# One plain fp32 product in two 64-column tiles in place of three products of rounded halves

## What was changed

All products of rounded halves become one fp32 product, issued as two tiles of 64 output partitions each; so do the folds, the transposes of probabilities and of attention's outputs, and the gate product, whose contraction is padded with zeros to 128. All rounding and subtracting steps are dropped, and with them the buffers of halves. The experts' weights have four buffers of their own, and the first four chunks are loaded before attention. LoRA's tiles are padded to 128 partitions by memsets that precede its loads.

```diff
-            def three(dst, lhs, rhs, contraction, **more):
-                n = 0
+            def halves(dst, lhs, rhs, contraction):
                 for at in contraction:
-                    for a, b in ((0, 0), (0, 1), (1, 0)):
-                        n += 1
-                        last = pe.matmul(dst, lhs(a, at), rhs(b, at), start=n == 1,
-                                         stop=n == 3 * len(contraction), **more)
+                    for c in range(2):
+                        rows = slice(64 * c, 64 * c + 64)
+                        last = pe.matmul(dst[rows], lhs(at)[:, rows], rhs(at),
+                                         start=at == contraction[0], stop=at == contraction[-1])
                 return last
...
             def lora(of, loaded, part, m):
...
                 for k in range(KD):
-                    last = pe.matmul(of[0][:, k * 256:k * 256 + 256],
-                                     lora_c[:, m * 256 + k * 128:m * 256 + k * 128 + 128],
-                                     lora_p[:, m * 256:m * 256 + 256], start=True, stop=True)
+                    last = halves(of[0][:, k * 256:k * 256 + 256],
+                                  lambda _: lora_c[:, at + k * 128:at + k * 128 + 128],
+                                  lambda _: lora_p[:, part, at:at + 256], range(1))
...
             def project(of, slot, t):
...
-                three(of[0], lambda a, k: w_parts[a][:, slot, k, col:col + 128],
-                      lambda b, k: t_parts[b][:, k, half * 512:half * 512 + 512], range(KD)) \
+                halves(of[0], lambda k: w_raw[:, slot, k, col:col + 128],
+                       lambda k: h_t[:, k, half * 512:half * 512 + 512], range(KD)) \
                     .then_inc(filled, 1)
...
                     if kind == "T":
...
-                            last = pe.transpose(unit_bank("T", n, not at)[:, b * 128:b * 128 + 128],
-                                                probs[:, n % 2, b * 128:b * 128 + 128], id_sb[:, :])
+                            last = halves(unit_bank("T", n, not at)[:, b * 128:b * 128 + 128],
+                                          lambda _: probs[:, n % 2, b * 128:b * 128 + 128],
+                                          lambda _: id_sb[:, :], range(1))
...
-            def up(c, slot, half):
+            def up(c, s, loads, half):
...
-                    last = three(bank[2 + 2 * slot + m][:, :],
-                                 lambda a, k: w_parts[a][:, slot, 0, m * 256 + k * 128:
-                                                         m * 256 + k * 128 + 128],
-                                 lambda b, k: t_parts[b][:, k, cols], range(KD))
+                    last = halves(bank[2 + 2 * (s % 2) + m],
+                                  lambda k: up_sb[:, s, m * 256 + k * 128:m * 256 + k * 128 + 128],
+                                  lambda k: h2_t[:, k, cols], range(KD))
...
-                return pe.matmul(bank[6 + slot][:, :], w_hi[0:GK, slot, 0, 512:UPW],
-                                 gate_t[:, half], start=True, stop=True)
+                halves(bank[6 + s % 2], lambda _: up_sb[:, s, 512:UPW],
+                       lambda _: gate_t[:, cols], range(1)).then_inc(gated, 1)
...
                 for b in range(4):
-                    dst = bank[b // 2][:, (b % 2) * 256:(b % 2) * 256 + 256]
-                    for a, w in ((0, 0), (0, 1), (1, 0)):
-                        last = pe.matmul(dst, o_parts[a][:, slot, b * 128:b * 128 + 128],
-                                         wo_parts[w][:, slot, 0], start=False, stop=True,
-                                         skip_group_check=True)
+                    for t in range(2):
+                        rows = slice(64 * t, 64 * t + 64)
+                        at = b * 128 + 64 * t
+                        last = pe.matmul(bank[b // 2][rows, (b % 2) * 256:(b % 2) * 256 + 256],
+                                         probs[:, s % 2, at:at + 64], down_sb[:, s],
+                                         start=False, stop=True, skip_group_check=True)
```

More of the change, by code:

```diff
@@ L19 @@
 SHARED = 3
-GK = 2 * E + 1
+GK = E + 1
 UPW = 5 * 128
@@ L108, in build @@
         w_raw = sb("w_raw", [128, 2, KD, PW])
[L109 to L115, removed]
+        lora_p = sb("lora_p", [128, 2, 4 * D])
+        lora_c = sb("lora_c", [128, 4 * D])
         wo_raw = sb("wo_raw", [128, 2, 2, D])
-        wo_hi = sb("wo_hi", [128, 2, 2, D], f32r)
-        wo_lo = sb("wo_lo", [128, 2, 2, D], f32r)
+        up_sb = sb("up_sb", [128, 4, UPW])
+        down_sb = sb("down_sb", [128, 4, D])
+        gate_t = sb("gate_t", [128, T])
         q_t = sb("q_t", [128, 2, 2, T])
@@ L222, in build @@
         rot_a_done, rot_b_done, rotated = sem("rot_a_done"), sem("rot_b_done"), sem("rotated")
[L223 to L230, removed]
-            sem("logits"), sem("lg_done"), sem("lg_exp"), sem("gating"), sem("gates_done"),
[L232 to L238, removed]
+        wo_gated = sem("wo_gated")
+        res_done, z_done, z_turned, z_kept = (
+            sem("res_done"), sem("z_done"), sem("z_turned"), sem("z_kept"))
+        logits, lg_done, lg_exp, gating, gates_done, g_turned, gates_kept = (
+            sem("logits"), sem("lg_done"), sem("lg_exp"), sem("gating"), sem("gates_done"),
+            sem("g_turned"), sem("gates_kept"))
+        up_done, gated, silu_done, mul_done, act_done = (
+            sem("up_done"), sem("gated"), sem("silu_done"), sem("mul_done"), sem("act_done"))
         down_done, y_scaled, y_done, stored = (
@@ L320, in move_values, with load_up, load_down @@
                 sp.dma_start(v_off[64:128, slot, :], v_sb[0:64, slot, :]).then_inc(v_moved[slot], 16)
-            load_lora(0)
+            sp.wait_ge(padded, 2)
+            def load_up(c, s):
+                sp.dma_start(up_sb[:, s], w_up[bass.ds(c, 1)].rearrange("o p n -> (o p) n")) \
+                    .then_inc(ld_up[s], 16)
+            def load_down(c, s):
+                sp.dma_start(down_sb[:, s], w_down[bass.ds(c, 1)].rearrange("o p n -> (o p) n")) \
+                    .then_inc(ld_down[s], 16)
+            load_lora(0, 0)
             sp.dma_start(wm_sb[:, :, 3 * D:5 * D], w_mod[:, :, 3 * D:5 * D]).then_inc(ld_mod_b, 16)
@@ L338, in _ @@
             sp.dma_start(mask_sb[:, :, :], mask).then_inc(ld_mask, 16)
-            sp.wait_ge(lora_lo, 2)
-            load_lora(2)
+            for s in range(4):
+                load_up(s, s)
+                load_down(s, s)
+            sp.wait_ge(filled, 3)
+            load_lora(2, 0)
             _, kept, _, value, _ = ahead("V", 3)
@@ L348, in step @@
                 if "G" in kinds:
-                    sp.wait_ge(lora_lo, p + 3)
-                    load_lora(p + 3)
-                    sp.wait_ge(w_lo_done, p * 3 + 3)
+                    sp.wait_ge(filled, p * FILLS + FILLS_AHEAD)
                     load_pair(p + 2, slot)
-                    sp.wait_ge(wo_lo_done, p + 1)
-                    load_wo(p + 2, slot)
+                    load_lora(p + 3, 1 - slot)
                 if "V" in kinds:
@@ L359, in step @@
                     move_values(1 - slot)
+                if "G" in kinds:
+                    sp.wait_ge(w_ready, p * 4 + 4)
+                    load_wo(p + 2, slot)
             steps(sp, PE_STEP, [], step)
[L363 to L375, removed]
             def next_chunk(n, c, s):
-                sp.wait_ge(up_w_lo, n - 3)
+                sp.wait_ge(up_done, n - 3)
                 load_up(c, s)
-                sp.wait_ge(down_w_lo, n - 3)
+                sp.wait_ge(down_done, n - 3)
                 load_down(c, s)
@@ L421, in rotate_b @@
                 pool.wait_ge(rot_b_done, count)
[L423 to L432, removed]
             pool.wait_ge(mod_ready, 3)
@@ L508, in _ @@
             act.sem_inc(o_kept, 1)
-            def split_lora_hi(n, used):
-                act.wait_ge(ld_lora, n * 16 + 16)
-                if used is not None:
-                    act.wait_ge(filled, used)
-                act.activation(lora_p[:, :], lora_raw[:, :], ACT.Copy).then_inc(lora_hi, 1)
+            act.sem_inc(ot_kept, 1)
             act.wait_ge(ld_c, 16)
@@ L601, in _ @@
                     keep_values(ahead(kind, n), n, 0)
-            for m in range(3):
-                hi_of_weights(ahead("G1", m), 1, m)
-            hi_of_wo(1, 0)
-            split_lora_hi(2, FILLS_AHEAD)
             def root_after(half):
@@ L644, in step @@
                         keep_values(fill(p, at[kind, n]), n, 1 - slot)
-                    if kind == "PH":
-                        hi_of_wo(p + 2, 1 - slot)
-                    if kind == "GH":
-                        hi_of_weights(fill(p, at["G", n]), slot, n)
-                    if kind == "GR":
-                        last_one = max(j for e, j in at.items() if e[0] in "GP")
-                        split_lora_hi(p + 3, fill(p, last_one)[4])
                     if kind == "E":
@@ L704, in _ @@
                 silu(c, c)
```

(210 more changed lines are left out.)

190 lines of the change are left out of this document (38 added, 152 removed), and 15 rows, old and new, of tables (ACT_STEP, DVE_STEP).

## The program it belongs to

```python
h = layernorm(x) * (1 + ca) + sa
x = x + ga * attention(h)          # rmsnorm, then Q, K, V with LoRA, 16 heads of 128, rope,
                                   # causal window of 64 keys, output projection with LoRA, + h
h = layernorm(x) * (1 + cb) + sb
x = x + gb * experts(h)            # softmax router, best 2 of 8 experts of 176, and a shared one of 352

def lora_proj(h, Wb, A, Bm, scale):
    return h @ Wb.T + h @ A.T @ Bm.T * scale
# an expert: silu(h @ w1) * (h @ w3) @ w2
```

## Where the time went without the edit

| | |
|---|---|
| time, median of 3 runs | 530.14 us (528.26 to 530.6) |
| span of the profiled execution | 528.1 us |
| PE busy | 463.4 us (88%), 3295 instructions |
| DVE busy | 385.5 us (73%) |
| POOL busy | 320.2 us (61%) |
| ACT busy | 291.9 us (55%) |
| chain that ended last | PE 46%, DVE 23%, POOL 14%, issue 10%, ACT 3%, DMA 2% |

### Its profile

The page is one execution under the profiler, slowest core; times in us unless marked ns, Lnnn a source line. Parts: engine busy times, 40 slices in busy tenths (PEclk is TensorE's granted clock), DMA queues, the critical chain, the costliest instruction groups (busy, mean ns, idle before and its releaser), DMA issues.

```text
span 528.1 us, 9827 instructions
## 1 busy us (share of the span) xinstructions
PE 463.4 (88%) x3295; PEld 385.8 (73%) x3297; DVE 385.5 (73%) x530; ACT 291.9 (55%) x768; POOL 320.2 (61%) x226
## 2 busy tenths in 40 slices
PE   2786589999999998998999998977699999999995
PEld 0674478877877887887887877856587777877874
DVE  2999987897897897897897897755555434454443
ACT  3663376656756656756656656475474444444441
POOL 2345676796796796796796797710134455445531
PEclk9979679999999999999999999999779999999999
DMA  8910330150150150150150120160021322332311
GB/s 256 313 57 1 74 110 2 27 161 0 27 158 0 26 158 0 25 159 0 23 160 0 23 53 2 27 187 2 26 71 48 123 81 97 104 87 88 104 50 40
DMA packets 17320, 38.95 MB, mean 74 GB/s; under 512 B 2384, under 2 KB 8656, under 8 KB 16784
## 3 DMA queue, kind: packets, MB, share of 16 engines
q1 hardware_dynamic: 17040, 38.26, 25.0%
q10 hardware_dynamic: 256, 0.39, 0.3%
HBM read 29.73 MB, written 1.05 MB: 58 GB/s over the span
## 4 chain that ended last, share of the span: by engine, by line
PE 46%; DVE 23%; POOL 14%; issue 10%; ACT 3%; DMA 2%; DVEq 1%; POOLq 0%; SPq 0%; ACTq 0%
PE bank L1108 29%; PE bank L1339 8%; POOL rot_b L419 5%; POOL rot_b L416 5%; DVE k_t L819 4%; DVE rot_a L812 3%; DVE q_t L819 3%; POOL w_lo L272 3%; DVE probs L949 2%; PE bank L1324 2%; POOL wo_lo L406 2%; PE bank L1239 2%; DMA lora_raw<-in_lora_pairs 2%; DVE w_raw L796 2%; PE bank L1248 1%
## 5 line engine op out<-in xcount | busy, mean ns | idle before, releaser
L1108 PE MATMUL bank<-hi_t,w_hi 128*128 128x512 f32 x240 | 102.1, 426 | 15.4 <-POOL w_lo L272 5.5
L416 POOL TENSOR_TENSOR rot_b<-qk_raw,sin_sb 64x512 f32<-64x512 f32 x60 | 90.0, 1499 | 29.9 <-DVE k_t L819 16.4
L1108 PE MATMUL bank<-lo_t,w_hi 128*128 128x512 f32 x240 | 97.5, 406 | 0.0
L1108 PE MATMUL bank<-hi_t,w_lo 128*128 128x512 f32 x240 | 97.1, 405 | 0.0
L419 POOL TENSOR_TENSOR rot_b<-qk_raw,sin_sb 64x512 f32<-64x512 f32 x60 | 93.0, 1550 | 4.7
L473 POOL TENSOR_TENSOR w_lo<-w_raw,w_hi 128x640 fp32r<-128x640 f32 x28 | 44.0, 1573 | 79.9 <-ACT w_hi L631 79.7
L655 ACT ACTIVATE probs<-probs,neg_max 128x128 f32<-128x128 f32 x128 | 49.7, 393 | 54.6 <-DVE neg_max L952 54.6
L812 DVE TENSOR_TENSOR rot_a<-qk_raw,cos_sb 128x512 f32<-128x512 f32 x64 | 78.0, 1228 | 1.4
L1108 PEld LDWEIGHTS bank<-hi_t,w_hi 128*128 128x128 f32 x240 | 47.4, 197 | 29.9 <-issue 15.1
L563 ACT ACTIVATE qk_raw<-bank 128x512 f32<-128x512 f32 x64 | 38.1, 595 | 31.8 <-PE bank L1108 23.2
L1108 PEld LDWEIGHTS bank<-hi_t,w_lo 128*128 128x128 f32 x240 | 47.1, 196 | 10.9
(11 more groups left out here) (152 smaller groups left out, 1229.7 us busy)
## 6 DMA issues: line engine op xcount, KB each, us to landing
w_raw<-in_w_up SPq DMA_DIRECT2D x28, 320.0 KB, 2.9
w_raw<-in_w_qkv SPq DMA_DIRECT2D x8, 768.0 KB, 6.9
v_off<-v_sb SPq DMA_DIRECT2D x8, 512.0 KB, 6.0
v_off<-v_sb SPq DMA_DIRECT2D x8, 448.0 KB, 4.0
wo_raw<-in_w_down SPq DMA_DIRECT2D x28, 128.0 KB, 2.0
lora_raw<-in_lora_pairs SPq DMA_DIRECT2D x9, 384.0 KB, 5.4
wo_raw<-in_w_o SPq DMA_DIRECT2D x8, 256.0 KB, 6.2
x_sb<-in_x SPq DMA_DIRECT2D x1, 1024.0 KB, 7.6
```

Of the source, the lines that this page charges most:

```text
L416: pool.tensor_tensor(out=rot_b[0:64, i % 2], in0=qk_raw[64:128, i % 4], in1=sin_sb[64:128, cols], op=ALU.mult).then_inc(rot_b_half, 1)
L1108: last = pe.matmul(dst, lhs(a, at), rhs(b, at), start=n == 1, stop=n == 3 * len(contraction), **more)
```

## On the chip

The edit cost 12.3% of the run time.

The changed kernel takes 594.67 us (median of 4 runs, 594.35 to 596.03) where the kernel before takes 529.91 us beside it: ratio 1.1235, 95% interval 1.1213 to 1.1257. It is 12% slower.

The account below looks back on a forecast made before the run. The prediction took TensorE to bound the kernel where the change acts. It summed about 530 + 56 (pairs) + 39 (chunks) - 16 (start and router) = 609 us and predicted 608 us, range 585 to 628.

Parts of the forecast that it names:

- TensorE's longer products: In pairs and chunks: TensorE sets the pace and fp32 products take longer, about +8.2 us per pair and +1.4 per chunk.
- The price per column: All fp32 products: 512 columns cost 0.85 us, as the scores do, against 0.69 us for three split products.
- The way to a faster kernel: Scores' 0.213 us is mostly fixed cost per instruction; longer products stream faster, chunks 4.2 us, total near 500 us; faster 0.06.
- The pairs: Attention pairs: +10.5 us of products less some 2.3 us of idle time filled, about +8.2 each, +56 over seven.
- 10.5 us of added products: Per pair on TensorE: projections +2.6, values and output products +2.3, folds +2.4, transposes +3.2 us.
- The chunks: Experts' chunks: up +0.66, down +0.29, gate +0.43, together +1.4 us on 4.80 us, times 28: +39 us.
- the term of the down product: In each chunk of the experts: the down product takes 0.29 us longer.
- Start and router: Kernel start and router's stretch: conversions they wait for go, about -16 us, partly repaid by slower products there.

## Afterwards

### Why the prediction was right, and where it was off

The forecast was slower, 608 us in a range of 585 to 628; measured were 594.67 us, against 529.91 us before. The direction and its cause were right. That the time lies in the range is in part luck, as the end of this section shows. Point by point:

**That TensorE's longer products decide.** Right. The main cause of the outcome is that TensorE, already the fullest engine, takes 0.86 us for 512 columns of plain fp32 where the three fp32r products took 0.69 us, and the same 0.86 us for four transposed blocks or a fold, which had taken 0.4 to 0.5 and 0.24 us. With the splitting dropped but TensorE's old products kept, on constant operands, the kernel took 484.92 us; with the fp32 products it takes 594.67 us. The products cost 110 us, of which 10.5 us are two stops told of below, and all the rest of the change (no splitting, padded contractions, other buffers) returned 45. The Trainium skill, "FP8 and Floating Point Precision", section "TensorE Precision Notes", says that true fp32 takes 4 passes through the array. The trace agrees: 0.86 us against 0.229 us for one fp32r product of 512 columns is a ratio of 3.75.

**The price per column, read from the scores.** Right. The price was read from the scores of the kernel before, fp32 products in two 64-column tiles and only 128 columns long. They gave 0.213 us for 128 full-width columns, so 0.85 us for 512, and 0.86 us was measured at 128, 256 and 512 columns alike. The way to a faster kernel that was held against it, a fixed cost in the short products that long ones would spread, was not found. Nor do the two tiles cost anything: as one tile of 128 columns a projection took 1.71 us, the same.

**The pairs: +8.2 us each forecast, +5.4 us measured.** This step failed, in one term. Of the 10.5 us of added products, I let only 2.3 us be filled from idle time, reading 2.7 us as all that TensorE had idle. By an estimate it had 5.1 us that streamed nothing: 39.65 us less the 34.5 us left when the forecast's 10.5 is taken from the 45.0 us that a pair takes now. With the splitting dropped and TensorE's old products kept, a pair takes 37.06 us, so 2.6 us of them went with the splitting: TensorE's idle time fell from 2.7 to 0.65 us. Of those 2.7 us the trace of the kernel before puts 1.4 down to low halves that came late and 1.3 to the adding of folds on VectorE, which also did part of the splitting. Of the other 2.5 us, 0.65 are the waits left in that run, and the remaining 1.9, by this estimate, lie in the change between 128- and 64-column tiles, which the kernel before makes around its scores and its products with values. No run measured that in the kernel before itself, but two show it in the changed one: when its fp32 products were issued as one 128-column tile each, a pair took 47.2 us in place of 45.0, and with the transposes alone at 128 columns, the product behind each took 0.15 us longer. The change uses 64-column tiles throughout the pairs and so pays no switch. These switches hide in a busy time, because the records of matmuls carry a tail that covers the gap. The Trainium skill, "TensorEngine Tiling (Array Packing)", section "Key Properties", says that a change of tiling mode drains TensorE; the traces agree that a change costs time, with 0.10 to 0.16 us at each in these runs.

**Not foreseen: the turns of the loop.** At two turns TensorE stops for 3.5 and 3.4 us, and the scores behind run at half pace (3.44 us against 1.75; the mean granted clock of that pair is 0.97, so some of it ran at the 1.2 GHz level). Together that is 10.5 us, 16% of the 66.1 us between the profiled spans. A turn of the changed loop, which is two pairs, has some 970 matmul and as many weight-load records. In its second and its third turn the queue of instructions moved nine packets each. With the transposes put back as transposes of 128 columns a turn has some 770 of each, with one 128-column tile per product some 610, in the kernel before some 630: in the second and third turn of these three that queue moved no packet, and none of them stopped. So the changed kernel alone fetches its loop anew at each turn. That the stop is the wait for this fetch is inferred; no run changed the loop alone. The Trainium skill, "Runtime: NRT & Kernel Launch", section "Instruction fetch mechanics", says that a taken branch whose target isn't in the current window of two pages waits for a fetch, and gives TensorE room for 2048 instructions, refilled in blocks of 256. The traces fit the room, not a window of two such blocks: a turn of some 1550 records fetched nothing, and one of some 1940, beside its waits and branches, did. In the prediction this term stood at nothing.

**The chunks: +1.4 us each forecast, +1.22 us measured.** The price was right, the term of the down product was mis-sized. The sum gave it +0.29 us, as if its twelve products had taken 1.42 us; the chain of the kernel before has 1.63 us for them and that of the changed kernel 1.73, so +0.10. The 0.2 us between lie behind the gate product, in one of two gaps around it in the kernel before: its weight load came 0.35 us after the one before it had ended, and the next another 0.25 us after. These gaps aren't waits for low halves: the program has no wait ahead of the gate product, and the halves that the down product needs were done before the gate product began. With TensorE's old products, but the gate product padded from 17 to 128 rows of contraction, they were gone and a chunk took 4.41 us in place of 4.80. That the 17 rows make them is likely but not shown alone.

**Start and router: -16 us forecast.** Too much. The first scores come 6.8 us earlier, the last pair gains 0.7 us, and the router's stretch some 3 us: about -10.

The misses of the pairs (32 us without the turns, for 56) and of the chunks (34, for 39) were in part made up by the turns (10.5, for nothing) and the start (-10, for -16). The total was nearer than its terms, and that is luck: without the stops at the turns, which no step foresaw, the time would have been about 584 us, just below the range.

### What to carry to other kernels

Before rounding work is traded for an exact product, compare columns on the engine that sets the end: here 0.86 us of fp32 replaced 0.69 us of fp32r on an engine with 93% of a pair's time, and all that the others were spared could at best fill its gaps. Take the pace from distances of starts, and count as idle everything between the streaming time and the period, switches of tile size among it, and not only what the profile shows as idle. Look at how many instructions a turn of a loop holds before cutting products into smaller tiles.

### What the runs showed of the hardware that was not expected

- Two fp32 tiles of 64 columns, side by side, take as long as one of 128: 1.71 to 1.72 us per projection either way.
- A change between 128- and 64-column tiles costs TensorE time: four transposed blocks and the return took 0.58 + 0.15 us among 64-column products, and a pair with 128-column fp32 products took 47.2 us against 45.0 us with 64-column tiles throughout. Issued as wide fp32 products, four transposed blocks took 0.89 us between 128-column neighbours and 0.98 us before 64-column ones.
- A true fp32 transpose among 64-column products is hardly cheaper than a plain product with the identity: 0.73 against 0.88 us for four blocks.
- A loop whose turn held some 1940 matmuls and weight loads stopped TensorE 3.4 to 3.5 us at each turn, and the clock fell behind it; turns of 1550 and fewer didn't stop. The longer one moved nine packets of instructions in each later turn, the shorter ones none.
- Around a product with 17 rows of contraction, among products of 128 rows, TensorE's weight loads stood idle 0.35 us before and 0.25 us behind. With that product at 128 rows, in a run that also dropped the splitting, there was no gap.
